# Attention on one Trainium2 core: row strips, two heads per PSUM bank, the channel sum on GpSimd, and 4 of 64 channel exponentials per body on VectorE in seven passes

### What does this kernel compute?

```python
# x: [32, 256, 128]; H = 16 heads of D = 8; 16 channels (WL)
cos_pm = jnp.cos(phase_modulators)                 # [16 channels, 16 heads]
def wl_step(acc, wl):
    cpm, iw = wl
    m = cpm[None, :, None, None]
    scores = jnp.einsum('bhqd,bhkd->bhqk', Q * m, K * m) * SCALE
    scores = scores * jnp.cos(KERR * scores * scores)
    attn = jax.nn.softmax(scores, axis=-1)
    out = jnp.einsum('bhqk,bhkd->bhqd', attn, V)
    return (acc + out * iw, None)
acc, _ = jax.lax.scan(wl_step, acc0, (cos_pm, interference_weights))
combined = (acc / 16).transpose(0, 2, 1, 3).reshape(B, S, E)
return combined @ Wo + bo
```

### What was edited?

Of the 64 exponentials of a body, 4 are computed on VectorE, in seven elementwise passes over 2048 columns each (`exp_pass`): scale into the bits of a float, split exponent and mantissa, and correct the mantissa by a quartic that is factored into two quadratics. The passes go one to a cell, into a fifth slot of `ex`. K is kept once, not in four masked copies: a score matmul takes the 32 rows of its head, and the matmuls of two heads alternate. The bursts between cells are twice as wide, over two PSUM banks. The cells of two heads alternate; a cell of one head and that of the other accumulate in one bank, so one transpose serves both. The division's last step, the weighing and the sum over channels go to GpSimd (`fold`), four times a body. The bias `bo` is folded into the output product through a row of constants.

```diff
+PAIRS, HPP = 2, 2
+PAIR_CELLS = HPP * WL // 2
+CELLS = PAIRS * PAIR_CELLS
+V1 = HD + 1
+OFFLOADED = {8: 0, 15: 7}
+PASSES = 7
+ACT_PAIR = 2 * PAIR_CELLS - len(OFFLOADED)
+SLOTS = 4 + (1 if OFFLOADED else 0)
...
+EXP_TOP = 64 * 2 ** 23
+MANTISSA, ONE_BITS, EXPONENT = 0x007FFFFF, 0x3F800000, 0x7F800000
+QA, QB, QC, QD = -2.20090898, 14.1460673, 2.04437128, 2.66380447
...
+def plan_of(first, last):
+    plan = [[] for _ in range(CELLS)]
+    for b in range(BPQ):
+        plan[b].append(("st", (1, b)))
     if not first:
+        plan[7].append(("turn", 0))
+        plan[8].append(("wo", 0))
     if not last:
+        plan[4].append(("k", 0))
+        plan[5].append(("q", 0))
+        plan[6].append(("v", 0))
+        for n in range(PAIRS * BPQ):
+            plan[(10, 11, 12, 13, 17, 18, 19, 20)[n]].append(("nat", (n // BPQ, n % BPQ)))
+        plan[22].append(("peak", 0))
+        for b in range(BPQ):
+            plan[24 + b].append(("st", (0, b)))
     return plan
+PROLOGUE = ([("k", 0), ("q", 0), ("v", 0)] + [("nat", (n // BPQ, n % BPQ)) for n in range(PAIRS * BPQ)] +
+            [("peak", 0)] + [("st", (0, b)) for b in range(BPQ)])
...
+                def fold(i, half, first, last=False):
+                    h = i * 4 + half
...
+                    pool.wait_ge(sums_ready, h + 1)
+                    iw = s.iw16[:, (half % 2) * 8:(half % 2) * 8 + 8].rearrange("p (w o) -> p w o", o=1)
+                    nc.gpsimd.tensor_tensor(gain[:].rearrange("p w c j -> p w (c j)"),
+                                            sums[:].rearrange("p w c j -> p w (c j)"),
+                                            iw.to_broadcast([P, WL // 2, 8 * HPP]), ALU.mult).then_inc(fold_step, 1)
+                    pool.wait_ge(fold_step, n + 1)
+                    flat = turned[:].rearrange("p w c s -> p (w c) s")
+                    both = flat[:, :, 0:HPP * V1].rearrange("p m (j d) -> p m j d", d=V1)[:, :, :, 0:HD]
+                    nc.gpsimd.tensor_tensor(both, both, gain[:].rearrange("p w c (j o) -> p (w c) j o", o=1)
+                                            .to_broadcast([P, 64, HPP, HD]), ALU.mult).then_inc(fold_step, 1)
+                    for k, n8 in enumerate((32, 16)):
+                        pool.wait_ge(fold_step, n + 2 + k)
+                        nc.gpsimd.tensor_tensor(flat[:, 0:n8, 0:HPP * V1 - 1], flat[:, 0:n8, 0:HPP * V1 - 1],
+                                                flat[:, n8:2 * n8, 0:HPP * V1 - 1], ALU.add).then_inc(fold_step, 1)
+                    pool.wait_ge(fold_step, n + 4)
+                    pair = both[:, 0:8], both[:, 8:16]
+                    to = att[:, :, (half // 2) * 16:(half // 2) * 16 + 16].rearrange("p c (j d) -> p c j d", d=HD)
...
+                    if half % 2 == 0:
+                        nc.gpsimd.tensor_tensor(to, *pair, ALU.add).then_inc(folded, 1)
+                    else:
+                        nc.gpsimd.tensor_tensor(both[:, 0:8], *pair, ALU.add).then_inc(fold_step, 1)
+                        pool.wait_ge(fold_step, n + 5)
+                        pool.wait_ge(folded, h)
+                        nc.gpsimd.tensor_tensor(to, to, both[:, 0:8], ALU.add).then_inc(folded, 1)
...
+                    for h in range(PAIRS):
+                        if h == 0:
+                            act.wait_ge(work_used, bursts_before(i))
+                        else:
+                            act.wait_ge(work_used, bursts_before(i) + (place("st", (1, BPQ - 1), first, last) + 1))
+                        for c in range(PAIR_CELLS):
+                            m, jj = (i * PAIRS + h) * PAIR_CELLS + c, c % HPP
+                            if not (isinstance(i, int) and m < 2):
+                                act.wait_ge(cell_done, m - 1)
+                            for k in range(2):
+                                if c in OFFLOADED and k == 1:
+                                    continue
+                                w = 2 * (c // HPP) + k
...
+                                nc.scalar.activation(ex[:, 2 * jj + k].rearrange("p b k q -> p (b k q)"),
+                                                     st[:, h, jj].rearrange("p b q -> p (b q)"), ACT.Exp,
+                                                     scale=scale).then_inc(exp_done, 1)
...
+                    if not isinstance(n, int) or n >= 2:
+                        pe.wait_ge(work_used, n - 1)
...
+                        h, b = k
+                        if k == (0, 0):
+                            pe.wait_ge(work_used, n0 + (at("q", 0) + 1))
                         for qc in range(2):
+                            for jj in range(HPP):
+                                strip = slice((h * HPP + jj) * STRIP, (h * HPP + jj + 1) * STRIP)
+                                ins = nc.tensor.matmul(psum[:, slot + jj, qc * SEQ:(qc + 1) * SEQ],
+                                                       qs[strip, b, qc * P:(qc + 1) * P], km[strip, b, :],
+                                                       start=(qc == 0), stop=(qc == 1), skip_group_check=True)
...
+                def pv(i, h, c):
+                    pair, jj = i * PAIRS + h, c % HPP
+                    pe.wait_ge(exp_done, pair * ACT_PAIR + units_through(c))
+                    odd = 2 * jj + 1
+                    if c in OFFLOADED:
+                        pe.wait_ge(vec_exp_done, pair * len(OFFLOADED) + (sorted(OFFLOADED).index(c) + 1))
+                        odd = 4
+                    group = pair * (PAIR_CELLS // HPP) + c // HPP
+                    if jj == 0 and not (isinstance(i, int) and group < 4):
+                        pe.wait_ge(pv_used, group - 3)
                     if c == 0:
+                        pe.wait_ge(v_ready, pair + 1)
                     for kc in range(2):
                         for b in range(BPQ):
+                            ins = nc.tensor.matmul(psum[STRIP * b:STRIP * (b + 1), PV + (c // HPP) % 4, :],
+                                                   v_now[:, b, kc, h * HPP + jj, :],
+                                                   ex[:, 2 * jj:odd + 1:odd - 2 * jj, b, kc, :],
+                                                   start=(jj == 0 and kc == 0), stop=(jj == 1 and kc == 1))
+                    ins.then_inc(cell_done, 1)
...
+                        ins = nc.vector.tensor_scalar(km[:].rearrange("p b q -> p (b q)"),
+                                                      banks.rearrange("p a q -> p (a q)"), gp[:, GKA:GKA + 1], None, ALU.add)
...
+                def exp_pass(k, i, h, c):
+                    order = sorted(OFFLOADED).index(c)
+                    unit = (i * PAIRS + h) * len(OFFLOADED) + order
+                    n, jj = unit * (PASSES - 1), c % HPP
+                    e = ex[:, 4].rearrange("p b k q -> p (b k q)")
+                    power, f = bits[:].bitcast(F32), frac[:].bitcast(F32)
+                    if k == 0:
+                        if h == 0:
+                            dve.wait_ge(work_used, bursts_before(i))
+                        else:
+                            dve.wait_ge(work_used, bursts_before(i) + BPQ)
+                        if not (isinstance(i, int) and unit == 0):
+                            dve.wait_ge(vec_exp_done, unit)
+                        w = 2 * (c // HPP) + 1
+                        factor = s.chan_bits[:, bass.ds((i % GROUPS) * (HPG * WL) + (h * HPP + jj) * WL + w, 1)]
+                        nc.vector.tensor_scalar(bits[:], st[:, h, jj].rearrange("p b q -> p (b q)"), factor,
+                                                float(EXP_TOP), ALU.mult, ALU.add).then_inc(pass_done, 1)
+                    elif k == 1:
+                        dve.wait_ge(pass_done, n + 1)
+                        nc.vector.tensor_scalar(frac[:], bits[:], MANTISSA, ONE_BITS, ALU.bitwise_and,
+                                                ALU.bitwise_or).then_inc(pass_done, 1)
+                    elif k == 2:
+                        dve.wait_ge(pass_done, n + 2)
+                        nc.vector.tensor_scalar(bits[:], bits[:], EXPONENT, None, ALU.bitwise_and).then_inc(pass_done, 1)
+                    elif k == 3:
+                        dve.wait_ge(pass_done, n + 3)
+                        if not (isinstance(i, int) and unit == 0):
+                            before = sorted(OFFLOADED)[order - 1]
+                            pair = i * PAIRS + h - (1 if order == 0 else 0)
+                            dve.wait_ge(cell_done, pair * PAIR_CELLS + (before + 1))
+                        nc.vector.scalar_tensor_tensor(out=e, in0=f, scalar=QA, in1=f, op0=ALU.add,
+                                                       op1=ALU.mult).then_inc(pass_done, 1)
+                    elif k == 4:
+                        dve.wait_ge(pass_done, n + 4)
+                        nc.vector.scalar_tensor_tensor(out=f, in0=f, scalar=QC, in1=f, op0=ALU.add,
+                                                       op1=ALU.mult).then_inc(pass_done, 1)
```

(176 more changed lines are left out.)

222 lines of the change are left out of this document (73 added, 149 removed).

### What did one profiled run look like?

One profiled execution on the slowest core, in us unless ns is written; L12 is line 12 of the kernel. 1 busy time (PEld: TensorE's weight loads), 2 busy tenths in 40 slices (PEclk: granted clock), 3 DMA queues, 4 the chain that ended last, 5 costly groups with the idle time before them and its releaser, 6 DMA issues. The chain is left out here.

```text
span 4150.9 us, 66255 instructions
## 1 busy us (share of the span) xinstructions
PE 3493.6 (84%) x23502; PEld 1521.4 (37%) x23502; DVE 2515.6 (61%) x3829; ACT 3914.3 (94%) x2432; POOL 175.1 (4%) x206
## 2 busy tenths in 40 slices
PE   6798888898888888888888888889888888889658
PEld 3353333333333333333333333334333333333124
DVE  4666665566666655566665655566665656566346
ACT  5569999999999999999999999999999999999965
POOL 2420000000000000000000000000000000000012
PEclk9899999999999999999999999999999999999979
DMA  2000000000000000000000000000000000000001
GB/s 57 1 1 1 1 0 0 0 0 0 0 0 0 0 0 0 0 0 0 0 0 0 0 0 0 0 0 0 0 0 0 0 0 0 0 0 0 1 1 41
DMA packets 17051, 10.67 MB, mean 3 GB/s; under 512 B 240, under 2 KB 16624, under 8 KB 17008
## 3 DMA queue, kind: packets, MB, share of 16 engines
q1 hardware_dynamic: 17008, 10.10, 0.9%
HBM read 5.91 MB, written 4.19 MB: 2 GB/s over the span
## 5 line engine op out<-in xcount | busy, mean ns | idle before, releaser
L757 ACT ACTIVATE ex<-st 128x2048 f32<-128x2048 f32 x2048 | 3711.6, 1896 | 53.4 <-DVE st L889 36.1
L829 PE MATMUL att_psum<-ex,v_now 128*32 128x512 f32 x16384 | 1969.9, 598 | 538.4 <-ACT ex L757 538.4
L943 DVE STREAM_TRANSPOSE turned<-att_psum 128x512 f32<-128x512 f32 x1024 | 729.2, 712 | 1222.2 <-PE att_psum L829 1219.2
L829 PEld LDWEIGHTS att_psum<-ex,v_now 128*32 128x32 f32 x16384 | 427.7, 109 | 1690.7 <-ACT ex L757 892.8
L789 PE MATMUL att_psum<-km,qs 128*128 128x256 f32 x2048 | 510.2, 393 | 3.5 <-DVE km L861 3.5
L801 PE MATMUL att_psum<-qs,km 128*128 128x256 f32 x2048 | 508.8, 392 | 1.0 <-DVE qs L879 1.0
L789 PEld LDWEIGHTS att_psum<-km,qs 128*128 128x128 f32 x2048 | 369.7, 190 | 252.1 <-issue 207.9
L801 PEld LDWEIGHTS att_psum<-qs,km 128*128 128x128 f32 x2048 | 368.4, 189 | 250.0 <-issue 182.8
L874 DVE TENSOR_REDUCE peak<-att_psum 128x2 f32<-128x512 f32 x512 | 345.7, 686 | 80.2 <-PE att_psum L789 80.2
L889 DVE COPY st<-att_psum 128x512 f32<-128x512 f32 x512 | 330.2, 675 | 18.7 <-PE att_psum L801 18.7
L911 DVE TENSOR_TENSOR weighed<-turned,gain 128x1024 f32<-128x1024 f32 x128 | 250.4, 1956 | 4.4
(11 more groups left out here) (142 smaller groups left out, 1372.3 us busy)
## 6 DMA issues: line engine op xcount, KB each, us to landing
x<-in_x_dram SPq DMA_DIRECT2D x8, 512.0 KB, 7.5
out_dram<-x SPq DMA_DIRECT2D x4, 1024.0 KB, 5.1
groups<-in_groups_dram SPq DMA_DIRECT2D x1, 650.0 KB, 7.0
params<-in_params_dram SPq DMA_DIRECT2D x1, 632.0 KB, 6.5
early<-in_early_dram SPq DMA_DIRECT2D x1, 392.0 KB, 3.4
```

Of the source, the lines that this page charges most:

```text
L757: nc.scalar.activation(ex[:, w % 4].rearrange("p b k q -> p (b k q)"), st[:, j].rearrange("p b q -> p (b q)"), ACT.Exp, scale=scale).then_ ...
L829: ins = nc.tensor.matmul(psum[STRIP * b:STRIP * (b + 1), PV + c % 4, :], v_now[:, b, kc, j, :], ex[:, 2 * (c % 2):2 * (c % 2) + 2, b, kc, ...
L943: nc.vector.transpose(turned[:, 2 * pair:2 * pair + 2].rearrange("p w c s -> p (w c s)"), psum[:, PV + c % 4, :]).then_inc(pv_used, 1)
```

### How long did it take before?

| what | value |
|---|---|
| time, median of 3 runs | 4153.64 us (4153.03 to 4155.62) |
| span of the profiled execution | 4150.9 us |
| ScalarE (ACT) busy | 3914.3 us, 94% |
| TensorE (PE) busy | 3493.6 us, 84% |
| VectorE (DVE) busy | 2515.6 us, 61% |
| GpSimd (POOL) busy | 175.1 us, 4% |
| first and last start of a channel exponential | 244.4 us, 3971.4 us |

### What was expected?

ScalarE was taken to bound the attention stage, with VectorE second: 4153.6 - 232 (fewer exponentials) - 3 (start and tail) + 17 (waits), near 3935 us. Range: 8 in 10 between 3905 and 4030 us; faster 0.87, same 0.02, slower 0.11.

### Faster or slower?

Change in run time: -0.5%.

The changed kernel took 4132.15 us (4130.9 to 4134.52) against 4153.44 us: ratio 0.995, 95% interval 0.9936 to 0.9964. It is 21 us faster, 0.5%, where 218 us were forecast.

What follows compares the result with a forecast made beforehand.

Steps and rivals of the forecast that it cites:

- ScalarE sets the pace, so 128 fewer units are 232 us less: Attention stage: ScalarE, 115.5 of 116 us busy, keeps 60 of 64 exponentials a body; at 1.81 us each, 232 us less.
- 10 to 30 us of waits from bunching and from GpSimd: Attention stage: a few ScalarE waits where passes, bursts and transposes bunch, and GpSimd holding up VectorE: 10 to 30 us in all.
- VectorE keeps up, 94 us a body: Attention stage: VectorE has 43 us left of 72 and gains 51 us of passes: 94 of 109 us, busy but second.
- GpSimd's sum is about 5 us and costs VectorE some waits: Attention stage: about 5 us for each of four halves, 21 us a body, some of it expected to show in VectorE.
- The strongest way to slower, all passes at 2.3 us and VectorE the bound: Attention stage: passes 64, other work 43, GpSimd waits 13 make VectorE 120 us a body, kernel 4265 us; slower overall 0.11.
- TensorE has no more columns than before: Attention stage: TensorE's column count does not grow with the change; no time was added or taken off for it.
- A shorter start and a slightly longer tail, 3 us less together: Prologue with 16 wider evacuations instead of 36, perhaps 5 us less; tail ending in GpSimd's sum, perhaps 2 us more.

### Why was the prediction wrong?

The main cause: ScalarE lost 228.5 us waiting for TensorE. It waited at two places in each body, both brought in by the change, while no engine was full. The one was a long wait, 139 us in all, behind the output product, which needs an evacuation that VectorE made late: its passes were slowed by GpSimd's sum, and its transposes waited 204.6 us for that sum. The other was four short waits a body, 89 us in all, at the offloaded exponentials. With both taken away (the output product moved 13 cells on, the exponentials' slots used in turn) the kernel took 3920.84 us instead of 4132.15. Taken away alone, they gave 103 and 110 us.

- *ScalarE sets the pace, so 128 fewer units are 232 us less.* Right in size: its busy time fell by 237 us where 232 were forecast. That this reaches the end was the condition, and it did not hold.
- *10 to 30 us of waits from bunching and from GpSimd.* This is the step that failed: the waits were 228.5 us. The prediction compared loads per body (VectorE 94 of 109 us), and set the waits at a part of the 21 us a body that it gave GpSimd, as one lump sum. It did not follow the list of one body cell by cell, where a lag of two cells already stops ScalarE.
- *The slots.* It was not noticed at all that offloading half a cell takes away half of ScalarE's lead. At an offloaded cell ScalarE has one unit, 1.8 us, to do while TensorE needs 1.92 us and the handovers for the product that frees the next slots. The wait of about 0.7 us came four times a body, and stayed with VectorE's passes cut to 64 columns (4022.4 us). With the slots used in turn, all else as in the changed kernel, it went (4022.26 us).
- *VectorE keeps up, 94 us a body.* Right on average, 96.5 us, but in part by luck: the passes took 58 us a body where 51 were forecast, and all else about 38 where 43 were. And the sum of busy times left out 6.4 us a body in which VectorE's transposes waited for GpSimd. So it came late for one evacuation, which the output product one cell later needed. TensorE stood idle 2.7 us for it, and its clock fell to 0.50 once in each body. ScalarE waited 4.5 us where the clock fell behind the output product, and 6.1 us where it fell ahead of it. At half clock the output product took 3.78 us instead of 2.05, and the next two cells 5.1 to 5.3 instead of 3.72. By an estimate from these rows the half clock is about 1.5 of the 4.5 us, and 3.1 of the 6.1.
- *GpSimd's sum is about 5 us and costs VectorE some waits.* In the tail, without passes beside it, it took 5.5 us, as forecast; in mid-attention 9.5. The two-input passes were slowed from 2.28 to 3.0 us. With most of the sum left out the kernel took 4026.99 us, 105 less, and only the long wait had gone; with the passes cut to 64 columns the long wait shrank too, so it takes both. That VectorE and GpSimd slow each other was foreseen; that it would decide a wait of TensorE was not. The Trainium skill, "SBUF — State Buffer", section "Who interferes with whom", says that a VectorE instruction with two SBUF inputs contends with a GpSimd instruction that reads SBUF; by that rule, the trace agrees: 3.02 us with the sum and 2.28 without.
- *The strongest way to slower, all passes at 2.3 us and VectorE the bound.* It did not happen: the three one-input passes took 1.2 to 1.3 us, as forecast.
- *TensorE has no more columns than before*, taken as neutral. The 32-row strips leave the columns as they are but not the time: with nothing offloaded the kernel took 4114.3 us, 39 less than before, since in cells with a score burst TensorE had paced ScalarE at 3.78 us in place of 3.60.
- *A shorter start and a slightly longer tail, 3 us less together.* They were 4 us more: the first exponential started at 245.0 us in place of 244.4, and the time behind the last one grew from 177.6 to 181.1 us.

The sum: -39 for the rebuild with its start and tail, -230 for 128 units of 1.80 us, +228 of waits, and +18 for units of 3474.6 us in all where 1920 back to back would be 3456 (each unit after a wait adds 0.1 us): 4153 - 23 = 4130 us, measured 4132. That the kernel with both faults taken away, 3920.84 us, comes near the forecast of 3935 is in part luck: the rebuild's 39 us had not been foreseen, and 33 us of waits are left in it.

### What carries over to other kernels?

Taking work off the engine that sets the pace also shortens the time that its lead covers: count, cell by cell, how long the producer can run on its free buffers against what the consumer needs for one cell, and give the freed slot back to the ring. When bursts are moved into another engine's list, put the consumer of an evacuation several cells behind it, since an engine with a load of 83% on average can still be late at one place. An engine that works in order loses time twice beside another: in slower instructions, which its busy time shows, and in waits for the other's result, which it doesn't. Test a rebuild and an offload apart: here the rebuild alone was the faster of the two.

### What did the runs show of the hardware?

- Row strips: eight float32 matmuls of 128x256 outputs took 1.13 us with 32 contracted rows, two heads alternating, against 1.99 us with 128 rows; a single one was not shorter by its own record (about 0.40 us both). Eight such records add up to more than either stretch, so matmuls overlapped in both kernels, and more of them with the strips.
- GpSimd additions in SBUF (544 and 272 columns) took 1385 and 778 ns alone, and 3313 and 2717 ns beside VectorE's two-input passes. Its weighing of 1024 columns, which starts ahead of the next pass, stayed at 2.03 us in both; the pass that started 0.43 us into it stretched from 2.28 to 3.74 us.
- A GpSimd copy of 326 columns took 2292 ns beside a pass and 457 ns without passes.
- TensorE was granted 0.50 of its clock from 2016 to 2022 us, at the end of an idle time of 2.69 us. With the output product moved and the slots in turn, it stood idle for 1.9 us once a body, and the clock fell there in only 8 of the bodies; ScalarE waited 2.28 us in these and 0.64 in the others. With nothing offloaded the clock stayed at 1.00 from 1100 to 2028 us. The Trainium skill, "TensorE: Matmul & The Clock Gate", section "What's actually happening", says that the granted clock follows how busy the engine was lately; the trace agrees in the body with the 2.69 us.
